# Transposing softmax numerators as pairs of 64-row transposes, with the low part taken in one operation

**Profile.** One profiled execution on the slowest core, in us unless ns is written; L12 is line 12 of the kernel. 1 busy time (PEld: TensorE's weight loads), 2 busy tenths in 40 slices (PEclk: granted clock), 3 DMA queues, 4 the chain that ended last, 5 costly groups with the idle time before them and its releaser, 6 DMA issues. The chain is left out here.

```text
span 5054.4 us, 111111 instructions
## 1 busy us (share of the span) xinstructions
PE 4617.2 (91%) x42376; PEld 3103.1 (61%) x42376; DVE 3894.2 (77%) x7484; ACT 3937.8 (78%) x4967; POOL 618.5 (12%) x680
## 2 busy tenths in 40 slices
PE   7777769586999999999999999999999999978996
PEld 4455556352666666666666666666666666655664
DVE  7666745494888888888888888888888888867667
ACT  4355534253999999999999999999999999964452
POOL 3233323251000000000000000000000000001110
PEclk9888889797999999999999999999999999999998
DMA  6666623378999999999999999999999999961112
GB/s 189 195 155 157 160 92 111 106 252 256 341 358 360 352 357 359 339 350 357 352 359 363 351 343 357 353 352 357 364 339 352 361 347 339 340 237 46 41 33 67
DMA packets 530843, 1376.89 MB, mean 272 GB/s; under 512 B 49281, under 2 KB 253953, under 8 KB 525249
## 3 DMA queue, kind: packets, MB, share of 16 engines
q1 hardware_dynamic: 520064, 1357.88, 77.9%
q0 software_dynamic: 8192, 8.40, 0.5%
q10 hardware_dynamic: 2112, 4.19, 0.2%
HBM read 720.11 MB, written 650.18 MB: 271 GB/s over the span
## 5 line engine op out<-in xcount | busy, mean ns | idle before, releaser
L2126 DVE TENSOR_TENSOR f_lo<-f_t_ps,f_hi 128x512 f16<-128x512 f32 x2048 | 1319.7, 686 | 362.3 <-ACT f_hi L2170 308.1
L2176 ACT ACTIVATE f_s<-f_s,f_neg_max 128x1024 f32<-128x1024 f32 x1024 | 1171.7, 1144 | 1.3 <-DVE f_neg_max L2119 1.3
L2068 PE MATMUL f_t_ps<-f_id,f_s 128*128 128x128 f32 x8192 | 1122.8, 280 | 9.4 <-DVE f_lo L2126 9.4
L2164 ACT ACTIVATE f_g<-f_g_ps 128x1024 f32<-128x1024 f32 x1024 | 1050.1, 1025 | 96.8 <-PE f_g_ps L2023 56.4
L2068 PEld LDWEIGHTS f_t_ps<-f_id,f_s 128*128 128x128 f32 x8192 | 874.8, 141 | 377.0 <-issue 299.1
L2170 ACT ACTIVATE f_hi<-f_t_ps 128x1024 f16<-128x1024 f32 x1024 | 1050.1, 1025 | 13.6 <-PE f_t_ps L2068 12.8
L2112 DVE CUSTOM_DVE_ANT_0 f_s<-f_s_ps,f_s,f_run_max 128x1024 f32<-128x1024 f32 x768 | 979.7, 1276 | 25.2 <-PE f_s_ps L2058 12.7
L2016 PE MATMUL f_g_ps<-f_p,f_qv 128*128 128x512 f16 (+1 forms) x2240 | 618.1, 365 | 39.2 <-DMA f_qh<-q_tab 31.7
L2080 PE MATMUL f_o_ps<-f_v,f_hi 128*128 128x129 f16 x8192 | 650.8, 221 | 0.4 <-ACT f_hi L2170 0.4
L2050 PE MATMUL f_s_ps<-f_k,f_qc 128*128 128x512 f16 x2048 | 611.9, 380 | 19.5 <-DVE f_run_max L2112 18.6
L2080 PEld LDWEIGHTS f_o_ps<-f_v,f_hi 128*128 128x128 f16 x8192 | 563.4, 98 | 12.1 <-ACT f_hi L2170 0.5
(11 more groups left out here) (225 smaller groups left out, 5877.1 us busy)
## 6 DMA issues: line engine op xcount, KB each, us to landing
f_s<-g_tab SPq DMA_DIRECT2D x1024, 512.0 KB, 5.9
g_tab<-f_g SPq DMA_DIRECT2D x768, 512.0 KB, 4.8
g_tab<-f_g SPq DMA_DIRECT2D x256, 576.0 KB, 4.5
win_k<-qk_t SPq DMA_DIRECT2D x64, 448.0 KB, 10.1
qk_t<-qkv_qk_o SPq DMA_DIRECT2D x32, 512.0 KB, 4.5
q_tab<-tab_qo SPq DMA_DIRECT2D x16, 1024.0 KB, 4.5
win_v<-v_rows SPq DMA_DIRECT2D x128, 110.0 KB
v_tab<-tab_vo SPq DMA_DIRECT2D x16, 516.0 KB
```

What stands on the lines that cost most here:

```text
L2068: tr = nc.tensor.transpose(t_ps[:, k, :], s_sb[:, n % RING, k * P:(k + 1) * P], id_sb[:])
L2126: nc.vector.tensor_tensor(lo_sb[:, n % 2, ks], t_ps[:, ks], hi_sb[:, n % 2, ks], ALU.subtract).then_inc(lo_half, 1)
L2164: nc.scalar.activation(g_sb[:, c * CH:(c + 1) * CH], g_ps[:], ACT.Copy).then_inc(g_copied, 1)
L2176: nc.scalar.activation(s_sb[:, n % RING], s_sb[:, n % RING], ACT.Exp, bias=neg_max[:, t % 2:t % 2 + 1], scale=sc).then_inc(exped, 1)
```

**Timings so far.**

| what | value |
|---|---|
| time, median of 3 | 5066.53 us (5065.58 to 5067.83) |
| the profiled execution | 5056.13 us, its span 5054.4 us |
| PE busy | 4617.2 us (91%) |
| DVE busy | 3894.2 us (77%) |
| ACT busy | 3937.8 us (78%) |
| transposes, L2068, x8192 | 1122.8 us busy |
| high part, L2170, x1024 | 1050.1 us busy, mean 1025 ns |
| low part, L2126, x2048 | 1319.7 us busy, mean 686 ns |
| exponentials, L2176, x1024 | 1171.7 us busy, mean 1144 ns |
| copy of the positional product, L2164, x1024 | 1050.1 us busy, mean 1025 ns |

**Task.**

```python
q = (x @ Wq + bq).reshape(B, S, H, dh)
k = (x @ Wk + bk).reshape(B, S, H, dh)
v = (x @ Wv + bv).reshape(B, S, H, dh)
p = (pe @ Wpos).reshape(S, H, dh)
content_score = jnp.einsum('bshd,bthd->bhst', q + u_bias, k)
pos_score = rel_shift(jnp.einsum('bshd,thd->bhst', q + v_bias, p))
score = (content_score + pos_score) / np.sqrt(D)
attn = jax.nn.softmax(score, axis=-1)
ctx = jnp.einsum('bhst,bthd->bshd', attn, v).reshape(B, S, D)
```

**Patch.** The transpose of each 128 x 128 block becomes two, one from each half of the rows (partitions 0 to 63 and 64 to 127), and each half writes its own part of the PSUM tile, a bank of its own. The high part and the low part read PSUM in that order and write SBUF in the order that it had before. The low part is one operation of 1024 columns instead of two of 512, and its semaphore counts once for a step; all transposes of a step wait for it.

```diff
-        t_ps = m.psum("t_ps", [P, 8, P])
+        t_ps = m.psum("t_ps", [P, 2, 8, HD])
...
+        def by_half(tile):
+
+            return tile.rearrange("p k (a q) -> p a k q", a=2)
...
             def turn(n):
                 pe.wait_ge(exped, n + 1)
+                if n >= 1:
+                    pe.wait_ge(lo_made, n)
                 for k in range(8):
-                    if n >= 1 and k % 4 == 0:
-                        pe.wait_ge(lo_half, 2 * n - 1 + k // 4)
-                    tr = nc.tensor.transpose(t_ps[:, k, :], s_sb[:, n % RING, k * P:(k + 1) * P], id_sb[:])
+                    for half in range(2):
+                        src = slice(half * HD, (half + 1) * HD)
+                        tr = nc.tensor.transpose(t_ps[:, half, k], s_sb[src, n % RING, k * P:(k + 1) * P], id_sb[src, src])
                 tr.then_inc(turned, 1)
...
-                pe.wait_ge(lo_half, 2 * n + 2)
+                pe.wait_ge(lo_made, n + 1)
...
             def low_part(n):
                 dve.wait_ge(hi_made, n + 1)
-                for half in range(2):
-                    ks = slice(half * 4, half * 4 + 4)
-                    nc.vector.tensor_tensor(lo_sb[:, n % 2, ks], t_ps[:, ks], hi_sb[:, n % 2, ks],
-                                            ALU.subtract).then_inc(lo_half, 1)
+                nc.vector.tensor_tensor(by_half(lo_sb[:, n % 2]), t_ps[:], by_half(hi_sb[:, n % 2]), ALU.subtract
+                                        ).then_inc(lo_made, 1)
...
-                nc.scalar.activation(hi_sb[:, n % 2], t_ps[:], ACT.Copy).then_inc(hi_made, 1)
+                nc.scalar.activation(by_half(hi_sb[:, n % 2]), t_ps[:], ACT.Copy).then_inc(hi_made, 1)
```

More of the change, by code:

```diff
@@ L1894, in flash_phase @@
         scored, added, maxed, exped = m.sem("scored"), m.sem("added"), m.sem("maxed"), m.sem("exped")
-        turned, hi_made, lo_half, weighed = m.sem("turned"), m.sem("hi_made"), m.sem("lo_half"), m.sem("weighed")
+        turned, hi_made, lo_made, weighed = m.sem("turned"), m.sem("hi_made"), m.sem("lo_made"), m.sem("weighed")
         o_copied, o_step, ctx_made = m.sem("o_copied"), m.sem("o_step"), m.sem("ctx_made")
```

**Predicted.** PE was taken to set the 3.2 us step; 0.35 us freed less 0.2 us given back left about 0.15, cut by ACT and DMA to 0.03 us in 1,024 steps, about 30 us: 5038 us, range 4985 to 5115.

**After the run.** The edit cost 1.1% of the run time.

The changed kernel took 5124.48 us (median of 4, 5120.16 to 5134.69) against 5067.18 us of the kernel before: ratio 1.011, 95% interval 1.0096 to 1.0123. It is slower by 57 us, about 0.06 us for each of the 1,024 steps.

The account below looks back on a forecast made before the run.

Parts of the forecast that it names:

- about 3.0 us, under the step: Attention loop of high part, low part, transposes: 1.02 + 1.2 + 0.6 us plus 0.15 us hand-overs, below the 3.2 us step.
- Comparing start times: First transpose moves from 2502.40 to wait for the low part's end at 2502.73; about 0.2 us given back.
- PE sets the step before the change: In the attention stage PE sets the step of about 3.2 us, with ACT and DMA slightly behind.
- 1.5% by which DMA was to lie behind PE: In the attention stage DMA has about 1.5% of the 3.2 us step to spare, 0.05 us, limiting PE's gain.
- The row halves overlap: Paired 64-row transposes overlap on PE and take 0.5 to 0.6 us instead of 0.93, freeing 0.35 us per step.
- feared serial weight loads: Float32 weight loads do not overlap or cost 75 ns each: sixteen take 1.2 us, kernel about 5320 us; slower overall 0.29.
- ACT and DMA cap the gain: PE's net 0.15 us per step is cut by ACT's 0.11 us idle and DMA's 0.05 us to 0.03 us.
- The milder slower case: Transpose pairs overlap only partly and the later start is not won back: 0.05 us per step, 5115 us; slower overall 0.29.
- The low part as one operation: On DVE, one low-part operation in place of two ends about 0.1 us earlier.

**Why the prediction was wrong.**

**The main cause.** The one PSUM tile of the transposes is written by PE, then read by ACT for the high part (the float16 copy) and by DVE for the low part (the remainder), and only then written again. The change puts the whole low part, and not half of it, ahead of every transpose. High part 1.03 us, low part 1.23, hand-over to PE 0.14, transposes 0.72 and 0.07 of other hand-overs make a loop of 3.19 us without slack, while the step before was mostly 3.15 us. In one step of four the loop makes PE late with a product that ACT has to copy, and that step grew from 3.32 to 3.42 us. Together it is 0.25 us for each of the 256 tiles, 64 us, against 57 us measured. It shows from both sides: the whole wait alone, with the old transposes, took 5397.5 us; the changed kernel with 0.06 us more of low part 5161.5 us, and with 0.27 us less 5018.8 us, where the changed kernel itself took 5124.5 and the kernel before 5067.2.

**The step that failed: "about 3.0 us, under the step".** The prediction had named this loop and mis-sized its terms. It took 1.02 + 1.2 + 0.6 us and 0.15 us of hand-overs, 2.97 us. Measured: 1.03, 1.23, 0.72 and 0.21 us. The largest error is the transposes: 0.5 to 0.6 us was a guess at when PE can go on to other work, which came out at 0.65 us; the loop needs the end of the last, 0.72 us. (Ends on PE are modelled, but the next high part starts 0.76 us after the first transpose, and that start is not.) A loop of 2.97 us would have fitted under a step of 3.15 us; the real one is 0.04 us over it.

**Comparing start times was misleading.** It was said that the first transpose, at 2502.40, would have to wait for 2502.73, and that the shorter transposes win this back. Start times of the old schedule do not show a loop: when the low part is late, the next one is late by as much. With the eight transposes of one row half waiting only for a low part of their own bank, they started early and 14 us were gained, since the other eight, 0.76 us with their hand-over, still stood behind the end of the low part.

**PE sets the step before the change: right.** The kernel before with 0.27 us less of low part took 5068.0 us, no change, so the loop did not hold it; with the short low part kept, the paired transposes alone brought it to 5018.8 us, so PE did. The forecast's 1.5% by which DMA was to lie behind PE is not a number that its rows give: they show DMA 99% busy in one stretch and 96% in another.

**The row halves overlap: right, by less than forecast.** Sixteen 64-row transposes in pairs hold PE for 0.65 us from the first to the next product, where 0.5 to 0.6 us was expected; eight full ones hold it for 0.93 us, sixteen unpaired ones for 0.89 us. The feared serial weight loads of 75 ns each, 1.2 us in all, did not come: the sixteen loads take 0.61 us together.

**ACT and DMA cap the gain: borne out for DMA, not for ACT.** Once the loop is out of the way, with the low part short in both kernels, the paired transposes gave 49 us (5018.8 against 5068.0 us); the forecast was 30 us, at most 80. DMA was 99% busy from 2000 to 4000 us, and there the paired transposes made the kernel advance 1.3% faster, but 2.7% faster from 4000 to 4400 us, where DMA was at 97%. In the first stretch DVE waited 74.7 us for the positional reads. ACT was busy for 1883 of 2000 us, less than the 1935 of the kernel before, so nothing shows that it capped the gain.

**The milder slower case,** pairs that overlap only in part and a later start that is not won back, at 0.05 us per step, 5115 us, was close in size: 0.25 us a tile, 0.06 us per step. Its later start is this loop seen from one side, but its price was not worked out from the loop. It was treated as a side case although only the loop's length decided between it and the gain. The low part as one operation saved 0.064 us and not 0.1.

**What to carry to other kernels.**

When a buffer without a second copy is written by one engine and read by two others in turn, add up that loop from first to last, each operation by its full duration to the end and each hand-over by its own measured size, and compare it with the step; do it before counting what the busiest engine saves. A finer release (half the buffer in its own bank) is worth what it lets run before the reader has finished, so a layout that puts both halves of every piece of work into both banks gives that away. Shortening the operation in doubt on an engine that looks idle, as a trial, tells at once whether it is on the loop: here 0.27 us less on DVE, which had idle time in both kernels, gained 106 us in the changed kernel and nothing in the kernel before. The trial kernel computes less than it should, and its time is only for reading.

**What the runs showed of the hardware that was not expected.**

- Unpaired 64-row transposes are nearly as good here as paired ones: with the low part shortened, 5022.0 us with the eight of one row half ahead of the eight of the other, and 5018.8 us in pairs. From 2000 to 4000 us DMA is 99% busy in both, and PE for 1959 us unpaired and 1856 us in pairs, so the equal times do not say that the transposes cost PE the same. The unpaired ones' first weight load starts 0.04 us after the start of the product ahead of them (2503.93 against 2503.89), that of the full transposes 0.31 us after it (2503.57 against 2503.26), when the product is nearly over. The Trainium skill, "TensorE: Matmul & The Clock Gate", section "Part 3: Packing small matmuls — row/col tiling", says that a weight load overlaps matmuls under way only where the row groups differ. The trace does not bear that out: the first load is for rows 0 to 63, and one of the two products that started 0.04 us before it, the one with `f_qh`, works on rows 0 to 63. What the trace shows is that a load for one row half goes in 0.04 us after the start of row-half products, and a load for all rows 0.31 us after it. That this is the whole of the 0.14 us between the last row-half product and the first product with the values (1.24 us with full transposes, 1.10 us with unpaired ones) was not tested.
- The hand-over from DVE to a PE that stands idle takes 0.14 us (0.15 us in the kernel with the whole wait alone), that from ACT to DVE 0.03 to 0.04 us and from PE's last transpose to ACT 0.04 us. One allowance for all hand-overs is too coarse at this scale.
- 64-row transposes of the two row halves in turn hold PE for 0.04 us each (0.65 us for 16), less than the 0.056 us of unpaired ones (0.89 us for 16), but not half.
